# Expert slots of a token tower kernel taken in pairs on every engine

## The chip, the cores and the metric

The kernel runs on one core of a Trainium2 chip. The metric is the device time of one execution in microseconds (us), lower being better. The engines are named as in the profile: PE (TensorE; PEld are its weight loads), DVE (VectorE), ACT (ScalarE), POOL (GpSimd) and SP (SyncE, which here only issues DMAs). Each engine has a sequencer of its own that reads registers, waits for semaphores and hands work to the engine; its rows have a q (POOLq, SPq).

## The reference

64 sequences of 128 tokens of width 192 go through an attention layer with a feed-forward block, a second attention-like term, and a mixture of experts, in float32:

```python
h = _L0_tok_ref(x, ...)                                  # embedding, attention, feed-forward, norms
h = h + _L0_attn_ref(_layernorm(h), Wq, Wk, betas)
h = h + _L0_ffn_ref(_layernorm(h), router_w, w1, w2)     # 8 experts, the best 2 per token
...
    probs = softmax(flat @ router_w.T);  topk_probs, topk_idx = top_k(probs, 2)
    balance = (1 + 0.1 * (probs.sum(0) - 1) + 0.01)[topk_idx]
    balanced = topk_probs / balance;  balanced = balanced / balanced.sum(-1)
    outs = silu(flat @ w1[e].T) @ w2[e].T                # 192 -> 512 -> 192, for the chosen experts
    combined = (outs of the chosen two * balanced).sum(1)
```

## The kernel before

The kernel has two phases. The first, to about 1360 us, takes the 64 sequences as tiles of 128 tokens through everything up to the router. It writes h to `out` and scatters each token's normalized row, with its token number and its router weights, into a table `regions` in DRAM, once for each of its two experts. Each expert has its own region there, so its rows lie together. The change leaves this phase alone.

The second phase is the experts. It has 136 slots (`SLOTS`). A slot is 128 rows of one expert. Each slot j goes through these steps, and n = j % 4 (`U` = 4) chooses its buffers:

- SP, `load_rows` (L447): reads the row's place from a table, waits until the rows of slot j-4 have been transposed and its destinations copied (`dest_ready`), and loads 128 rows into `xr[n]`.
- PE, `rows_T` (L842): two transposes to PSUM. ACT, `evacuate_rows` (L1030): copies them to `xeT[n%2]`.
- DVE, `fetch_weights` (L1426): reads the expert's number into a register (L1429), multiplies the router weights (L1433, `prod`), copies the expert's first weights to `w1_now[n%2]` (L1436) and its second weights to `w2_now[n]` (L1440), adds up `prod` (L1443), copies the destinations out of `xr` to `dest[n]` (L1446), takes the reciprocal (L1448) and forms `share` (L1450). The copy to `dest[n]` waits until the scatter of slot j-4 has landed.
- PE, `up` (L850): four products of 128 contraction rows (L858) and four with the remaining 64 rows, placed in the upper or lower half of the array (L862). In float32 each product is two matmuls in the trace, so a slot has 8 and 8.
- ACT: SiLU of the result to `ehT` (L1043).
- PE, `down` (L867): four products with 192 columns (L875), 8 matmuls in the trace.
- DVE, `evacuate_results` (L1453): multiplies by `share` into `yo[n%2]` (L1459); it waits until the scatter of slot j-2, which read the same `yo`, has landed. It is called the evacuation below.
- POOL, `add_results` (L580): waits for `yo`, reads two numbers from a table (L584) that say how many scatters must have landed so that no two experts add to one row at once, writes a small tick (L593) and scatters 128 rows into `out` with an add (L595).

`slot_tiles` writes out the first and the last four slots and puts a hardware loop of 32 rounds with four slots each around the rest. The order is written by hand: at step j, PE does `up(j)`, `rows_T(j+1)`, `down(j-1)`; DVE the evacuation of j-2 and `fetch_weights(j+1)`; ACT the SiLU of j and `evacuate_rows(j+1)`. Each engine works through its own list in order.

Of the kernel before, what the change touches and what calls it, by code (L numbers as in the profile page):

```python
# [13 lines left out]
P = 128  # L14
T = 64
D = 192
# [30 lines left out]
def tower_kernel(nc, tok, emb, pe, ident, hmask, w_qkv, bqk, rows, wo, w1, b1, w2, wa, betas, wqk,  # L47
                 rw, m1, m2, tri, counts, tile_no, out, regions):
    ctx = ExitStack()
    with ctx:  # L50
# [130 lines left out]
        dest = [sb(f"dest{b}", [P, 1], U32) for b in range(U)]  # L181
        xr = probT[:].rearrange("p h n -> p (h n)")[:, 0:U * W].rearrange("p (b w) -> p b w", b=U)
        xeT = prob[:, 0:4, :].rearrange("p (s c) n -> p s (c n)", s=2)
        ehT = prob2[:, 0:8, :].rearrange("p (s m) n -> p s (m n)", s=2)
# [195 lines left out]
        def slot_tiles(eng, body):  # L380

            for n in range(U):
                body(0, n)
            with eng.Fori(1, SLOTS // U - 1) as g:
                for n in range(U):
                    body(g, n)
            for n in range(U):
                body(SLOTS // U - 1, n)

# [19 lines left out]
        def _(sp):  # L409
# [45 lines left out]
            slot_tiles(sp, load_rows)  # L455
# [5 lines left out]
        def _(pool):  # L461
# [138 lines left out]
            slot_tiles(pool, add_results)  # L600
# [3 lines left out]
        def _(pe_):  # L604
# [245 lines left out]
            def up(g, n):  # L850

# [5 lines left out]
                for m in range(EM):  # L857
                    pe_.matmul(ps[:, 2 * s + m % 2, m // 2 * P:(m // 2 + 1) * P], w1_now[:, s, m * P:(m + 1) * P],  # L858
                               xeT[:, s, m % 2 * P:(m % 2 + 1) * P], start=(m < 2), stop=False, skip_group_check=True)
                for m in range(EM):  # L860
# [6 lines left out]
            def down(g, n):  # L867
# [5 lines left out]
                for q in range(EM):  # L873
                    m = q % 2 * 2 + q // 2
                    mm = pe_.matmul(ps[:, 6 + n % 2, 0:D], ehT[:, n % 2, q * P:(q + 1) * P],  # L875
# [4 lines left out]
            def shifted_by(stage, g, n, back):  # L880

                g, n = g + (n - back) // U, (n - back) % U
                if not isinstance(g, int) or 0 <= g < SLOTS // U:
                    stage(g, n)
# [9 lines left out]
            slot_tiles(pe_, expert_step)  # L894
# [4 lines left out]
        def _(act):  # L899
# [137 lines left out]
            def expert_step(g, n):  # L1037

                j = U * g + n
                act.wait_ge(up_ps, j + 1)  # L1040
                if later(j - 1):
                    act.wait_ge(down_ps, j - 1)
                act.activation(ehT[:, n % 2, :].rearrange("p (b k) -> p b k", b=2),  # L1043
                               ps[:, 2 * (n % 2):2 * (n % 2) + 2, 0:2 * P], ACT.Silu).then_inc(eh_ready, 1)
                g, n = g + (n + 1) // U, (n + 1) % U
                if not isinstance(g, int) or g < SLOTS // U:
                    evacuate_rows(g, n)


# [8 lines left out]
            slot_tiles(act, expert_step)  # L1058
# [3 lines left out]
        def _(dve):  # L1062
# [363 lines left out]
            def fetch_weights(g, n):  # L1426

# [6 lines left out]
                if later(j - 1):  # L1434
                    dve.wait_ge(up_ps, j - 1)
# [162 lines left out]
```

## Time and profile before

| | |
|---|---|
| median of 3 runs | 1861.0 us (1860.18 to 1864.68) |
| the profiled execution | 1863.8 us, its span 1862.0 us |
| expert phase, evacuation of slot 6 to that of slot 132 | 1406.77 to 1845.08 us |
| in it: PE, DVE, ACT, POOL busy | 96%, 59%, 25%, 56% |
| PE's granted clock over the span, in it | 0.983, 1.00 |

A timeline row gives the start and the duration in microseconds, engine and line, what is written from what, how many instructions are merged, and in brackets the engine's idle time before and what ended it. Two matmuls overlap in the array, so the pace is read from their starts. The tool infers who ended a wait; where the engine's sequencer was itself at work until then, that is the cause.

### The profile page before, as it was taken

The numbers are of one execution on the slowest core, as the hardware profiler recorded it, in microseconds if no ns is written. First come the engines' busy times: TensorE is split into PE (matmuls) and PEld (weight loads), VectorE is DVE, ScalarE is ACT, GpSimd is POOL, SyncE is SP. The second block draws the span as 40 slices with busy tenths as digits, with TensorE's granted clock in tenths as the row PEclk, the third lists the DMA queues.
The fourth block names the chain that finished last, engine by engine and source line by source line (L and its number), as shares of the span: only waits on it lengthen the run. The fifth ranks groups of instructions, "written<-read, shape, count | busy, mean of one in ns | idle before, by whom it ended". The sixth has DMA issues, their size and how long they took to land.

```text
span 1862.0 us, 51545 instructions
## 1 busy us (share of the span) xinstructions
PE 1759.5 (94%) x17042; PEld 1501.7 (81%) x17042; DVE 1356.6 (73%) x4649; ACT 1111.0 (60%) x4626; POOL 978.1 (53%) x1313
## 2 busy tenths in 40 slices
PE   3899999999999999999999999999758999999997
PEld 2688888888888888888888888888657888888886
DVE  1588888888888888888888888887655555555564
ACT  1578778778778778777777777777512222222221
POOL 2345555555555555555554554554325555555555
PEclk9899999999999999999999999999879999999999
DMA  7000000000000000000000000000023334333333
GB/s 250 8 11 19 26 21 19 25 21 19 26 21 20 26 21 20 26 21 19 25 21 19 26 22 19 26 21 15 25 58 56 57 57 59 56 58 59 56 58 43
DMA packets 63808, 67.79 MB, mean 36 GB/s; under 512 B 9857, under 2 KB 59522, under 8 KB 63362
## 3 DMA queue, kind: packets, MB, share of 16 engines
q0 software_dynamic: 28800, 32.85, 10.8%
q1 hardware_dynamic: 34242, 32.05, 5.7%
q8 instruction: 112, 1.84, 0.4%
q14 instruction: 78, 0.64, 0.1%
q10 hardware_dynamic: 576, 0.41, 0.1%
HBM read 30.02 MB, written 35.27 MB: 35 GB/s over the span
## 4 chain that ended last, share of the span: by engine, by line
PE 69%; DMA 14%; POOL 5%; issue 4%; POOLq 4%; DVE 2%; ACT 1%; SPq 1%; DVEq 0%; ACTq 0%
DMA out<-prob,dest 13%; PE ps L660 10%; PE ps L645 10%; PE ps L721 7%; PE ps L706 5%; PE ps L686 3%; PE ps L785 3%; POOLq L584 3%; PE ps L710 3%; PE ps L771 3%; PE ps L776 2%; POOL out L595 2%; POOL ptick_sb L593 2%; PE ps L610 2%; PE ps L692 2%
## 5 line engine op out<-in xcount | busy, mean ns | idle before, releaser
L914 ACT ACTIVATE prob<-ps,nmax 128x128 f32<-128x128 f32 x1536 | 546.0, 406 | 19.8 <-DVE nmax L1109 19.8
L914 ACT ACTIVATION_READ_ACCUMULATOR prob<-ps,nmax 128x1 f32 x1536 | 379.1, 247 | 0.0
L1043 ACT ACTIVATE prob<-ps 128x512 f32<-128x512 f32 x136 | 81.3, 598 | 358.9 <-PE ps L862 358.9
L1109 DVE TENSOR_REDUCE nmax<-ps 128x8 f32<-128x1024 f32 (+1 forms) x256 | 242.4, 947 | 51.7 <-PE ps L645 51.6
L595 POOL DMA_INDIRECT out<-prob,dest x136 | 217.6, 1600 | 49.1 <-issue 46.4
L660 PE MATMUL ps<-id_sb,prob 128*128 128x128 f32 x1536 | 233.1, 283 | 9.5 <-DVE prob L1120 4.1
L660 PEld LDWEIGHTS ps<-id_sb,prob 128*128 128x128 f32 x1536 | 179.9, 144 | 49.6 <-issue 39.2
L496 POOL TENSOR_TENSOR sd<-mv,half_sb 128x1 f32<-128x1 f32 x64 | 35.3, 552 | 346.3 <-DVE mv L1175 346.3
L858 PE MATMUL ps<-prob,w_now 128*128 128x128 f32 x1088 | 152.6, 284 | 23.2 <-DVE w_now L1436 21.4
L858 PEld LDWEIGHTS ps<-prob,w_now 128*128 128x128 f32 x1088 | 136.5, 193 | 43.5 <-DVE w_now L1436 37.5
L1120 DVE TENSOR_TENSOR prob<-prob,rsum 128x1024 f32<-128x1024 f32 x128 | 158.9, 1242 | 4.2
L905 ACT ACTIVATE probT<-ps 128x512 f32<-128x512 f32 x192 | 110.6, 609 | 84.7 <-PE ps L660 84.7
L593 POOL TENSOR_TENSOR ptick_sb<-half_sb 128x1 f32<-128x1 f32 x136 | 46.1, 339 | 185.9 <-DMA out<-prob,dest 116.8
L721 PE MATMUL ps<-w_sb,hid 128*128 128x192 f32 x768 | 139.8, 332 | 0.0
L721 PEld LDWEIGHTS ps<-w_sb,hid 128*128 128x128 f32 x768 | 123.1, 190 | 7.1 <-issue 0.2
L905 ACT ACTIVATE prob2T<-ps 128x512 f32<-128x512 f32 x192 | 116.9, 609 | 15.6 <-PE ps L660 15.5
L955 ACT ACTIVATE hid<-ps,b_sb 128x128 f32<-128x128 f32 x192 | 56.7, 367 | 95.0 <-PE ps L712 95.0
L483 POOL TENSOR_TENSOR prob<-prob,rsum 128x512 f32<-128x512 f32 x64 | 66.6, 1041 | 84.3 <-DVE rsum L1133 84.3
L474 POOL TENSOR_TENSOR x<-xg,pe_sb 128x192 f32<-128x192 f32 x64 | 83.5, 1304 | 39.8 <-DMA xg<-in_emb,idx_sb 39.7
L706 PE MATMUL ps<-h1T_sb,w_sb 128*128 128x128 f32 x768 | 102.6, 283 | 0.0
L706 PEld LDWEIGHTS ps<-h1T_sb,w_sb 128*128 128x128 f32 x768 | 90.5, 191 | 12.5 <-issue 12.5
L862 PE MATMUL ps<-prob,w_now 64*128 64x128 f32 x1088 | 98.3, 300 | 0.0
(234 smaller groups left out, 4908.6 us busy)
## 6 DMA issues: line engine op xcount, KB each, us to landing
probT<-regions SPq DMA_DIRECT2D x136, 100.5 KB, 1.9
m_sb<-in_m SPq DMA_DIRECT2D x2, 3072.0 KB, 15.8
out<-h_ring SPq DMA_DIRECT2D x64, 96.0 KB, 1.6
out<-prob,dest POOLq DMA_INDIRECT x136
regions<-xs,slot POOLq DMA_INDIRECT x128
w_sb<-in_w SPq DMA_DIRECT2D x2, 576.0 KB
xg<-in_emb,idx_sb POOLq DMA_INDIRECT x64, 3.4
regions<-zero_rows SPq DMA_DIRECT2D x1, 804.0 KB, 5.0
```

Of the source, the lines that this page charges most:

```text
L474: pool.tensor_tensor(x[:], xg[:], pe_sb[:], ALU.add).then_inc(x_ready, 1)
L595: pool.indirect_dma_start(out, bass.IndirectOffsetOnAxis(ap=dest[n][:, 0:1], axis=0), yo[:, n % 2, :], None, compute_op=ALU.add).then_inc( ...
L645: mm = pe_.matmul(dst[:, o:o + RH * P], (q if m < 4 else mix)[rows, :], (k_lo if m < 4 else k_hi)[rows, :, :].rearrange("p h n -> p (h n)" ...
L660: mm = pe_.transpose(dst[:, n * P:(n + 1) * P], src[:, 4 * part + n, :], id_sb[:])
L706: pe_.matmul((FA if m < h else FB)[:, m % h * P:(m % h + 1) * P], w1_sb[:, m * P:(m + 1) * P], lo if m < h else hi, start=(m % h == 0), st ...
L721: mm = pe_.matmul(ZZ, hid[:, m, :], w2_sb[:, m, :], start=(m == 0), stop=(m == FM - 1))
L858: pe_.matmul(ps[:, 2 * s + m % 2, m // 2 * P:(m // 2 + 1) * P], w1_now[:, s, m * P:(m + 1) * P], xeT[:, s, m % 2 * P:(m % 2 + 1) * P], sta ...
L862: mm = pe_.matmul(ps[:, 2 * s + m % 2, m // 2 * P:(m // 2 + 1) * P], w1_now[r:r + DT, s, EI + m // 2 * P:EI + (m // 2 + 1) * P], xeT[r:r + ...
L905: return act.activation(dst, src, ACT.Copy)
L914: e = act.activation(dst[:, h, :], src[:, h * P:(h + 1) * P], ACT.Exp, bias=nm[:, h:h + 1], accum_out=ls[:, h:h + 1])
L1109: return dve.tensor_reduce(dst[:, h0:h1], src[:, h0 * P:h1 * P].rearrange("p (h n) -> p h n", n=P), AX.X, ALU.max, negate=True)
L1120: return dve.tensor_tensor(buf[:, h0:h1, :], buf[:, h0:h1, :], rs[:, h0:h1, None].broadcast_to([P, h1 - h0, P]), ALU.mult)
```

## The change

PE, DVE, ACT, POOL and SP now go through the slots in pairs (j, j+1), with two pairs in a round of the loop. PE does the 128-row products of both slots, then the 64-row remainders of both, the transposes of slots j+2 and j+3, and `down` of j-2 and j-1. DVE reads two expert numbers at once, forms `prod`, sums, reciprocals and shares of both with the two copies of second weights between them, reads the numbers of j+2 and j+3, copies their first weights, and then evacuates j-2, copies the destinations of j, evacuates j-1 and copies the destinations of j+1. `ehT` has four buffers where it had two. The setup copies the first weights of slots 0 and 1 before the small table work, and no longer slot 0's other steps.

```diff
-        def slot_tiles(eng, body):
+        def slot_pairs(eng, body):
-            for n in range(U):
+            for n in range(0, U, 2):
                 body(0, n)
...
-            def expert_step(g, n):
-                up(g, n)
-                shifted_by(rows_T, g, n, -1)
-                shifted_by(down, g, n, 1)
+            def expert_pair(g, n):
+                up_full(g, n)
+                up_full(g, n + 1)
+                up_rest(g, n)
+                up_rest(g, n + 1)
+                shifted_by(rows_T, g, n, -2)
+                shifted_by(rows_T, g, n + 1, -2)
+                shifted_by(down, g, n, 2)
+                shifted_by(down, g, n + 1, 2)
...
-                if later(j - 1):
-                    act.wait_ge(down_ps, j - 1)
-                act.activation(ehT[:, n % 2, :].rearrange("p (b k) -> p b k", b=2),
+                if later(g):
+                    act.wait_ge(down_ps, j - U + 1)
+                act.activation(ehT[n].rearrange("p (b k) -> p b k", b=2),
...
-            def expert_step(g, n):
-                shifted_by(evacuate_results, g, n, 2)
-                shifted_by(fetch_weights, g, n, -1)
+            def expert_pair(g, n):
+                now = numbers(g, n, 0, 2)
+                weigh(g, n)
+                weigh(g, n + 1)
+                total(g, n)
+                total(g, n + 1)
+                second_weights(g, n, now[0])
+                inverse(g, n)
+                inverse(g, n + 1)
+                second_weights(g, n + 1, now[1])
+                share_of(g, n, now[0])
+                share_of(g, n + 1, now[1])
+                ahead = numbers(g, n, -2, 2)
+                if ahead:
+                    shifted_by(lambda g, n: first_weights(g, n, ahead[0]), g, n, -2)
+                    shifted_by(lambda g, n: first_weights(g, n, ahead[1]), g, n + 1, -2)
                 shifted_by(evacuate_results, g, n, 2)
+                destination(g, n)
+                shifted_by(evacuate_results, g, n + 1, 2)
+                destination(g, n + 1)
...
-            fetch_weights(0, 0)
+            first = numbers(0, 0, 0, 2)
+            first_weights(0, 0, first[0])
+            first_weights(0, 1, first[1])
```

DVE, in the loop, before: the end of one `fetch_weights` with the wait for a scatter (`added0`) ahead of reciprocal and share, then the evacuation, then the next `fetch_weights`.

```order
L1443 TENSOR_REDUCE both<-prod 128x1 [waits prod_ready]
L1446 CAST dest2<-probT 128x1 [waits added0]
L1448 RECIPROCAL both<-both 128x1 [waits both_ready]
L1450 ISA [waits inverse_ready]
L1450 TENSOR_TENSOR share<-prod,both 128x1
L1459 TENSOR_SCALAR prob<-ps,share 128x192 [waits added0,share_ready,down_ps]
L1429 ISA
L1429 TENSOR_LOAD expert_tab
L1429 ISA x2
L1433 TENSOR_TENSOR prod<-probT,rinv 128x8 [waits yo_ready,xr_in3]
L1436 ISA [waits up_ps]
L1436 COPY w1_now<-m1_sb 128x768
```

DVE, in the loop, after: the last third of a pair. L1450 is the reading of the numbers, L1477 the first weights, L1498 the evacuation (it writes `yo`, a part of `prob`), L1490 the destinations.

```order
L1450 ISA
L1450 TENSOR_LOAD expert_tab
L1450 ISA x4
L1476 REGISTER_ALU
L1477 ISA [waits up_ps]
L1477 COPY w1_now<-m1_sb 128x768
L1477 ISA [waits up_ps]
L1477 COPY w1_now<-m1_sb 128x768
L1498 TENSOR_SCALAR prob<-ps,share 128x192 [waits added0,share_ready,down_ps]
L1490 CAST dest2<-probT 128x1 [waits added0]
L1498 TENSOR_SCALAR prob<-ps,share 128x192 [waits added1,share_ready,down_ps]
L1490 CAST dest3<-probT 128x1 [waits added1]
```

Reciprocal and share have left the place between the scatter's landing and the evacuation; all of the next pair's reading and copying now stands between the second evacuation of a pair and the first of the next.

PE, in the loop, one slot before (L858 with 128 rows, L862 with 64, L847 and L848 the transposes, L875 `down`):

```order
L875 MATMUL ps<-w2_sb,prob2 128x192 [waits yo_ready,eh_ready,w2_ready]
L875 MATMUL ps<-w2_sb,prob2 128x192 x3
L853 REGISTER_ALU
L858 MATMUL ps<-prob,w1_now 128x128 [waits eh_ready,xe_ready,w1_ready]
L858 MATMUL ps<-prob,w1_now 128x128 x3
L862 MATMUL ps<-prob,w1_now 128x128 x4
L847 MATMUL ps<-id_sb,probT 128x128 [waits xe_ready,xr_in3]
L848 MATMUL ps<-id_sb,probT 128x128
```

PE, in the loop, one pair after, up to the transposes (L872 with 128 rows, L879 with 64, L862 and L863 the transposes), ahead of the two `down`:

```order
L872 MATMUL ps<-prob,w1_now 128x128 [waits eh_ready,xe_ready,w1_ready]
L872 MATMUL ps<-prob,w1_now 128x128 x3
L867 REGISTER_ALU
L872 MATMUL ps<-prob,w1_now 128x128 [waits eh_ready,xe_ready,w1_ready]
L872 MATMUL ps<-prob,w1_now 128x128 x3
L879 MATMUL ps<-prob,w1_now 128x128 x8
L859 ISA
L861 ISA [waits xr_in0]
L862 MATMUL ps<-id_sb,probT 128x128 [waits xe_ready]
L863 MATMUL ps<-id_sb,probT 128x128
L862 MATMUL ps<-id_sb,probT 128x128 [waits xe_ready,xr_in1]
L863 MATMUL ps<-id_sb,probT 128x128
```

Two slots share one passage from 128 rows to 64 and back, where each had its own, and the transposes of a pair stand together before the two `down`.

## Rows read from the trace of the kernel before

**Rows 1.** Busy time by stretch: stretch, its length, then busy us of each engine

```profile
1406.00:1845.00 439.00, 420.65 (x3275) 371.32 (x3275) 258.47 (x1009) 109.60 (x252) 245.18 (x253) 1.00 0.38 57
```

**Rows 2.** Timeline of PE over one slot, from one slot's down to the next

```profile
1605.91 1.47 PE L875 MATMUL ps<-w_sb,prob 128*128 128x192 f32 x8
...
1607.21 1.05 PE L858 MATMUL ps<-prob,w_now 128*128 128x128 f32 x8
...
1608.19 0.71 PE L862 MATMUL ps<-prob,w_now 64*128 64x128 f32 x8
...
1609.12 1.47 PE L875 MATMUL ps<-rows_sb,prob 128*128 128x192 f32 x8
```

**Rows 3.** Groups of weight loads, 1400 to 1850 us: busy, mean ns, idle before, releaser

```profile
L858 PEld LDWEIGHTS ps<-prob,w_now 128*128 128x128 f32 x1024 | 126.9, 191 | 40.4 <-DVE w_now L1436 34.5 <-issue 5.1
...
L862 PEld LDWEIGHTS ps<-prob,w_now 64*128 64x128 f32 x1024 | 67.1, 186 | 15.4
```

**Rows 4.** Timeline of DVE and POOL through one round of four slots

```profile
1602.19 0.42 DVE L1459 TENSOR_SCALAR prob<-ps,share 128x192 f32<-128x192 f32 x1 [0.55 <-DVE share L1450]
...
1604.72 1.84 POOL L595 DMA_INDIRECT out<-prob,dest  x1 [0.36 <-issue]
...
1604.94 0.42 DVE L1459 TENSOR_SCALAR prob<-ps,share 128x192 f32<-128x192 f32 x1
...
1605.77 0.17 DVE L1433 TENSOR_TENSOR prod<-probT,rinv 128x8 f32<-128x8 f32 x1 [0.41 <-DVE prob L1459]
...
1605.91 0.56 DVE L1436 COPY w_now<-m_sb 128x768 f32 x1
...
1606.39 0.55 DVE L1440 COPY hid<-m_sb 128x768 f32 x1
...
1606.64 0.36 POOL L593 TENSOR_TENSOR ptick_sb<-half_sb 128x1 f32<-128x1 f32 x1
...
1607.30 1.56 POOL L595 DMA_INDIRECT out<-prob,dest  x1 [0.30 <-issue]
...
1608.51 0.15 DVE L1446 CAST dest<-probT 128x1 uint32<-128x1 f32 x1 [1.50 <-DMA out<-prob,dest]
...
1609.02 0.42 DVE L1459 TENSOR_SCALAR prob<-ps,share 128x192 f32<-128x192 f32 x1
...
1611.47 1.56 POOL L595 DMA_INDIRECT out<-prob,dest  x1 [0.40 <-issue]
...
1615.03 0.15 DVE L1446 CAST dest<-probT 128x1 uint32<-128x1 f32 x1 [1.11 <-DMA out<-prob,dest]
...
1616.11 0.42 DVE L1459 TENSOR_SCALAR prob<-ps,share 128x192 f32<-128x192 f32 x1 [0.55 <-DVE share L1450]
```

**Rows 5.** Chain that ended last, POOL's sequencer: start, duration, what

```profile
1602.73 0.53 POOLq L584
...
1603.29 0.15 POOLq L584
...
1603.51 0.15 POOLq L584
```

**Rows 6.** Timeline of DVE: evacuations of slots 6 and 132

```profile
1406.77 0.42 DVE L1459 TENSOR_SCALAR prob<-ps,share 128x192 f32<-128x192 f32 x1 [0.62 <-DVE share L1450]
...
1845.08 0.41 DVE L1459 TENSOR_SCALAR prob<-ps,share 128x192 f32<-128x192 f32 x1
```

**Rows 7.** The row loads of SP (L453), all 136

```profile
DMA to landing us min/median/max: 1.8/1.9/3.0
```

**Rows 8.** Timeline of POOL: scatters of slots 68 and 69

```profile
1625.40 1.56 POOL L595 DMA_INDIRECT out<-prob,dest  x1 [0.41 <-issue]
...
1629.77 1.56 POOL L595 DMA_INDIRECT out<-prob,dest  x1 [0.47 <-issue]
```

**Rows 9.** Timeline at the start of the expert phase

```profile
1370.64 1.27 DVE L1474 TENSOR_TENSOR w_sb<-w_sb,until 1x1088 f32<-1x1088 f32 x1
...
1375.88 2.08 PE L858 MATMUL ps<-prob,w_now 128*128 128x128 f32 x8 [1.66 <-DVE w_now L1436]
...
1381.95 0.42 DVE L1459 TENSOR_SCALAR prob<-ps,share 128x192 f32<-128x192 f32 x1 [2.84 <-PE ps L875]
```

More of the change, by code:

```diff
@@ L878, in down @@
                 mm.then_inc(down_ps, 1)
[L880 to L884, printed above, removed]
-            def expert_step(g, n):
-                up(g, n)
-                shifted_by(rows_T, g, n, -1)
-                shifted_by(down, g, n, 1)
+            def expert_pair(g, n):
[7 more added lines that the diff above has]
+                shifted_by(down, g, n + 1, 2)
             rows_T(0, 0)
-            slot_tiles(pe_, expert_step)
+            rows_T(0, 1)
+            slot_pairs(pe_, expert_pair)
+            down(SLOTS // U - 1, U - 2)
             down(SLOTS // U - 1, U - 1)
@@ L1424, in _, with numbers, weigh @@
             dve.wait_ge(rinv_ready, 1)
-            def fetch_weights(g, n):
+            def numbers(g, n, back, count):
+                g, n = g + (n - back) // U, (n - back) % U
+                if isinstance(g, int):
+                    if g >= SLOTS // U:
+                        return None
+                    count = min(count, SLOTS - U * g - n)
+                return nc.values_load_multi_w_load_instructions(
+                    expert_tab[0:1, bass.ds(U * g + n, count)], engines=(mybir.EngineType.DVE,), min_val=0, max_val=E - 1)[1]
+            def weigh(g, n):
                 j = U * g + n
-                e = dve.value_load(expert_tab[0:1, bass.ds(j, 1)], min_val=0, max_val=E - 1)
                 dve.wait_ge(xr_in[n], 16 * (g + 1))
@@ L1433, in fetch_weights, with total, inverse, share_of @@
                 dve.tensor_tensor(prod[:, n, :], xr[:, n, D + 1:W], rinv[:], ALU.mult).then_inc(prod_ready, 1)
+            def total(g, n):
+                dve.wait_ge(prod_ready, U * g + n + 1)
+                dve.tensor_reduce(both[:, n:n + 1], prod[:, n, :], AX.X, ALU.add).then_inc(both_ready, 1)
+            def inverse(g, n):
+                dve.wait_ge(both_ready, U * g + n + 1)
+                dve.reciprocal(both[:, n:n + 1], both[:, n:n + 1]).then_inc(inverse_ready, 1)
+            def share_of(g, n, e):
+                dve.wait_ge(inverse_ready, U * g + n + 1)
+                dve.tensor_tensor(share[:, n:n + 1], prod[:, n, bass.ds(e, 1)], both[:, n:n + 1],
+                                  ALU.mult).then_inc(share_ready, 1)
+            def first_weights(g, n, e):
+                j = U * g + n
                 if later(j - 1):
@@ L1441, in fetch_weights, with destination @@
                                 ).then_inc(w2_ready, 1)
-                dve.wait_ge(prod_ready, j + 1)
-                dve.tensor_reduce(both[:, n:n + 1], prod[:, n, :], AX.X, ALU.add).then_inc(both_ready, 1)
+            def destination(g, n):
                 if later(g):
@@ L1446, in fetch_weights @@
                 dve.tensor_copy(dest[n][:], xr[:, n, D:D + 1]).then_inc(dest_ready, 1)
-                dve.wait_ge(both_ready, j + 1)
-                dve.reciprocal(both[:, n:n + 1], both[:, n:n + 1]).then_inc(inverse_ready, 1)
-                dve.wait_ge(inverse_ready, j + 1)
-                dve.tensor_tensor(share[:, n:n + 1], prod[:, n, bass.ds(e, 1)], both[:, n:n + 1],
-                                  ALU.mult).then_inc(share_ready, 1)
             def evacuate_results(g, n):
```

48 lines of the change are left out of this document (31 added, 17 removed).

## The prediction

> **What bounds the kernel now.** I read the busy times first, to see which engine looks full; then PE's timeline, for the pace it could keep; then the timelines of DVE and POOL side by side, for the ring of waits that repeats. Only the expert phase is touched. From the evacuation of slot 6 to that of slot 132 it takes 438.3 us [rows 6], 3.48 us a slot, or 6.96 us for two.
>
> PE is busy for 420.65 of 439 us [rows 1] and looks like the bound. Its own pace says otherwise: from one `down` to the next, with no wait between, the starts lie 3.21 us apart (1605.91 to 1609.12, [rows 2]), 6.42 us for two slots. The other 0.27 us a slot is waiting, and the weight loads of L858 show for what: DVE's copy of the first weights [rows 3]. DVE in turn waits for scatters. Follow one round of four slots in [rows 4]: evacuation 1602.19; its scatter L595 starts 2.53 us later, at 1604.72; it has landed at 1608.51, when the destination copy L1446 runs; the evacuation of the slot after next, which needs the same `yo`, follows at 1609.02. Its scatter starts 2.45 later, at 1611.47, has landed by 1615.03, and the next evacuation but one runs at 1616.11. That is a ring through `yo`'s two buffers: 2.53 + 4.30 + 2.45 + 4.64 = 13.92 us for four slots, or 3.48 a slot, which is the measured pace. So the ring of scatters sets the pace, with PE only 8% behind it. In the ring, from landing to evacuation, lie 0.51 us of destination copy, reciprocal and share, and 1.08 us where the loop's branch stands between share and evacuation (1615.03 to 1616.11); the branch is thus worth 0.55 every four slots.
>
> The profile often says that POOL's tick L593 waited for a scatter. In the stretch read here POOL's sequencer was reading its two numbers until just before [rows 5], so I count 2.45 us from evacuation to scatter as POOL's own work, not as a wait.
>
> **The change part by part.** Call a pair's two evacuations y and z.
>
> *PE's order.* The passage to 64 rows leaves the weight loads idle for 15.4 us in 128 slots, 0.12 us each [rows 3]. The 8 matmuls of L862 and the way back take from 1608.19 on; compared with the even pitch of L858 (0.98 us for 8 with the passage at its end, 1607.21 to 1608.19, [rows 2]) I put the way back at the same size or a little more, so a passage there and back costs 0.24 to 0.33 us. Half of them go, 0.24 to 0.33 us a pair, and PE's floor falls from 6.42 to about 6.1 to 6.2. The page "TensorEngine Tiling (Array Packing)" of the Trainium skill, section Key Properties, says that changing the tiling mode drains TensorE; the idle weight loads agree with it. PE isn't the bound, though, so this alone gives nothing.
>
> *What leaves the old ring.* Evacuation y now waits straight for the scatter two slots before, with share long done. The ring of one `yo` buffer is 2.45 (evacuation to scatter) + 3.6 (scatter to landing: 1611.47 to 1615.03 is 3.56, 1604.72 to 1608.51 is 3.79, [rows 4]) = 6.05 us a pair. Taken alone it would be below PE's floor.
>
> *What the new order adds.* After evacuation z, which waits for z's own scatter of the pair before, DVE must do the whole list of the next pair before it can evacuate y again. Call this time S. From starts in [rows 4]:
> - From evacuation to the first `prod` 0.83 us, for one number (1604.94 to 1605.77). A second number costs about 0.22 more (1603.29 to 1603.51, [rows 5]), and the destination copy in front some 0.1: 1.15.
> - The second `prod` and two sums, each of which waits for the result before it, to the first copy of second weights: about 0.55, an estimate from the 0.14 us between `prod` and copy (1605.77 to 1605.91) taken four times.
> - A copy has a pitch of 0.48 (1605.91 to 1606.39). The copies of second weights with the reciprocals between take 0.63, and shares and the next reading of two numbers come after: the sequencer can begin it only when the shares are handed over, about 1.05 after the first copy began, and it takes about 1.05 more. First weights therefore begin 2.1 after the second weights did.
> - Two copies of first weights: 0.95. Half of the branch's 0.55 a pair: 0.27.
>
> S = 1.15 + 0.55 + 2.1 + 0.95 + 0.27 = 5.0 us. Its range is 4.5 (the second reading hidden behind the copies) to 5.6 (each wait of the small steps 0.1 dearer).
>
> This closes a new ring over two pairs: y evacuated, y's scatter starts (2.45), z's scatter starts after it on POOL (2.5), z lands (3.6), z of the next pair is evacuated, DVE's list (5.0), y evacuated. POOL's pace between two scatters: 1.84 busy, tick 0.08 later, 0.66 to the next, 2.58 in all [rows 4]; with the shorter 1.56 it would be 2.30; a tick that meets a copy could make it 2.75. I take 2.5. Sum: 2.45 + 2.5 + 3.6 + 5.0 = 13.55 us for two pairs, 6.78 a pair against 6.96. Over 63 pairs that is 427 instead of 438.3 us: 11 us gained.
>
> *Destinations at the end.* The row load of a slot waits for the destination copy of the slot four before. That copy used to come three steps ahead of the transposes; now that of z's turn comes just ahead of the transposes of the next pair. From evacuation z: 0.36 to the copy, 0.15 for it, 0.2 for SP (an estimate, no row of its own), 1.9 to landing [rows 7], 0.1 to PE, 0.28 for a slot's transposes (1608.84 to 1609.12 by [rows 2]: what is left of 3.21 after 1.30, 0.98 and 0.65), 1.5 for `down` y, 0.1 to evacuation y: 4.6 us, 0.4 less than S. So it is hidden by DVE's list, and PE will be seen to wait for these loads, at no cost. If S were 4.5, this 4.6 would stand in its place; with a load of 3.0 us, the slowest of the 136, it costs 0.7 once.
>
> *Experts' borders.* The first slot of an expert may scatter only when all before it have landed. Slot 69's scatter starts 4.37 after that of 68 [rows 8]. Where such a slot comes second in a pair it breaks into the 2.5 of the new ring with 1.87; before, it delayed no later evacuation of the ring visibly, since 4.3 us lay between its neighbours anyway. Three such places lie in this stretch. Between nothing and 5.6 us; I take 3.6, as the ring of the other buffer catches a part.
>
> *The start.* PE waited for first weights until 1375.88, since DVE did the tables from 1370.64 on; the first evacuation came at 1381.95 [rows 9]. Now both first weights come before the tables, but `down(0)` comes only after the second pair's products. PE must do about four slots' products and two pairs of transposes first, at a clock that is low in places here. Between -0.5 and +4.5 us; I take 2.
>
> *POOL, SP and ACT.* They only write their steps in twos, in the same order. SiLU no longer waits for `down` of two slots before; ACT is busy 25% of the time, so nothing comes of it.
>
> Sum against the profiled execution of 1863.8: -11.2 + 3.6 + 2 = -5.6, 1858. The median of the runs, 1861.0, is 2.8 below that execution, so the forecast is 1855.4 to be compared with it, rounded to 1856 us.
>
> **The rivals.**
> 1. *The ring is shorter.* DVE's sequencer is seen to run ahead of the engine during long copies (copy to copy at 0.48 for 0.56 of work), so it may hide more of its readings. The load ring then puts the end at 4.6, and with POOL's pace 2.3 the ring is 2.4 + 2.3 + 3.55 + 4.6 = 12.85, 6.43 a pair: 33 us gained, and with the least for start and borders about 1830; the middle of this case is 1840. Against it: each evacuation now is followed by a full 0.41 us of idle DVE while it reads a single number.
> 2. *PE is the bound after all.* Then only passages count, and the phase falls to 6.2 a pair: 48 us gained, 1817 with borders and start. The 96% speak for it, the waits for weights against.
> 3. *Slower: POOL and DVE block each other.* L595 took 1.84 us where DVE's two copies ran beside it and 1.56 where they did not [rows 4]. Now four such copies a pair stand in the S that runs beside y's scatter, z's tick and z's scatter. If y's scatter takes 0.28 more, the tick 0.3 and z's 0.2, the ring is 14.3 or 7.17 a pair: 13 us lost, with borders and start 1880. It decides from 0.2 us of blocking a ring on, for 13.74 is where the gain is eaten up. The page "SBUF — State Buffer" of the Trainium skill, section "SBUF: two separate sides", says that a fp32 copy of VectorE within SBUF locks GpSimd out of a shared port, so that it can't write the descriptors of its own DMAs; the 1.84 against 1.56 agree. A longer S of 5.6 gives the same result by another way, 1875 to 1880.
>
> **How the numbers follow.** The forecast's case (6.65 to 6.9 a pair) has 0.45 and gives 1847 to 1863; rival 1 has 0.17, rival 2 0.05, rival 3 with a longer S 0.33. A measurement of this kernel can tell about 0.3%, 5.6 us, from no change: faster means below 1855.4, slower above 1866.6. Of the forecast's case half lies below 1855.4: 0.23 + 0.17 + 0.05 = 0.45 faster. Within: 0.22 and 0.05 of rival 3, 0.27. Slower 0.28. The range runs from inside rival 1 to inside rival 3: 1832 to 1884. Faster and slower hold most of it together, so the likeliest case's own range stands beside: 1847 to 1863.
>
> **What would show it.** Right: evacuations of y about 6.8 us apart, z 1.7 after y; z released by the landing of a scatter, y following DVE's copies of first weights without idle time; from evacuation z to the next y 5.0 us; the second transposes of a pair waiting on row loads by up to 1 us; PE busy about 91%. Rival 1: less than 4.7 from z to y. Rival 2: PE without waits, 6.2 a pair. Rival 3: L595 above 1.8 in most places, ticks above 0.5, two scatters of a pair 2.8 apart. The prediction is wrong in kind if y, too, waits for a landing, or if PE waits for first weights at each pair.

## The result and the profile after

| | before | after |
|---|---|---|
| median, us | 1861.76 (1860.18 to 1864.68, 4 runs) | 1869.99 (1869.49 to 1870.91, 4 runs) |
| profiled execution, us | 1863.8 | 1870.21 |
| last matmul ahead of the slots at | 1357.38 | 1355.49 |
| first evacuation at | 1381.95 | 1379.57 |
| evacuation of slot 6 at | 1406.77 | 1404.52 |
| evacuation of slot 132 at | 1845.08 | 1851.10 |
| slot 6 to slot 132 | 438.31 | 446.58 |

The change made the kernel slower by 0.44%: the ratio is 1.0044, with a 95% interval of 1.0029 to 1.0059. The forecast was 1856 us, so its range held the time and its sign was wrong. Of the 6.4 us between the two profiled executions, the 126 slots from 6 to 132 cost 8.27 and 0.4 lies behind them. Ahead of slot 6 the changed kernel is 2.25 ahead, but 1.89 of that was there before the first slot, in the phase that the change leaves alone. PE's last matmul ahead of the slots, before and after:

```profile
1357.38 0.60 PE L835 MATMUL ps<-imp,ones_sb 128*128 128x8 f32 x2 [1.94 <-DVE imp L1292]
...
1355.49 0.60 PE L850 MATMUL ps<-imp,ones_sb 128*128 128x8 f32 x2 [1.93 <-DVE imp L1310]
```

This start lies anywhere from 1354.37 to 1357.33 in the traces of the ten experiments, so it is no gain of the change. From this matmul to the evacuation of slot 6 it is 49.39 us before and 49.03 after.

Busy time of the changed kernel by stretch, the columns as in [rows 1]:

```profile
1406.00:1845.00 439.00, 396.92 (x3211) 365.25 (x3210) 239.15 (x991) 113.83 (x248) 231.01 (x248) 0.98 0.37 57
```

PE has become idler: 396.92 us of 439 in place of 420.65 [rows 1], 90%. The granted clock is no longer 1.00 over the stretch, but 0.98; where it fell comes below. The pace of PE between waits did improve. Timeline of PE in the changed kernel, one pair to the next (L872 are the 128-row products of two slots, L879 their 64-row remainders, L862 a transpose):

```profile
1555.39 1.95 PE L872 MATMUL ps<-prob,w_now 128*128 128x128 f32 x16
...
1557.27 1.16 PE L879 MATMUL ps<-prob,w_now 64*128 64x128 f32 x16
...
1559.35 0.33 PE L862 MATMUL ps<-id_sb,probT 128*128 128x128 f32 x1 [0.54 <-DMA probT<-regions]
...
1562.35 1.95 PE L872 MATMUL ps<-prob,w_now 128*128 128x128 f32 x16
```

The next pair starts 6.96 us after this one; only 0.54 of that is seen as waiting, at the transposes, for a row load. PE no longer waits for the first weights at L872 in this stretch. What the others wait for, in the view of waits of the changed kernel from 1406 to 1845 us (waiting instruction, releaser: total us, count, longest):

```profile
DVE prob L1498 <- DMA out<-prob,dest: 60.5, 60, 3.1
...
PE ps L862 <- DMA probT<-regions: 41.1, 58, 3.4
```

So one of the two evacuations (L1498) of nearly every pair still waits for a scatter, as the ring of the prediction has it. One pass of this ring, DVE and POOL in the changed kernel, in the order of time (L1458 `prod`, L1484 second weights, L1477 first weights, L604 the tick, L606 the scatter):

```profile
1554.91 0.40 DVE L1498 TENSOR_SCALAR prob<-ps,share 128x192 f32<-128x192 f32 x1
...
1557.34 1.56 POOL L606 DMA_INDIRECT out<-prob,dest  x1 [0.48 <-DVE prob L1498]
...
1558.50 0.63 POOL L604 TENSOR_TENSOR ptick_sb<-half_sb 128x1 f32<-128x1 f32 x1
...
1559.29 1.83 POOL L606 DMA_INDIRECT out<-prob,dest  x1 [0.16 <-issue]
...
1563.21 0.42 DVE L1498 TENSOR_SCALAR prob<-ps,share 128x192 f32<-128x192 f32 x1 [0.38 <-DMA out<-prob,dest]
1564.49 0.28 DVE L1458 TENSOR_TENSOR prod<-probT,rinv 128x8 f32<-128x8 f32 x2 [0.80 <-DVE prob L1498]
...
1564.97 0.56 DVE L1484 COPY hid<-m_sb 128x768 f32 x1
...
1567.44 1.36 DVE L1477 COPY w_now<-m_sb 128x768 f32 x2 [1.01 <-issue]
...
1568.71 0.40 DVE L1498 TENSOR_SCALAR prob<-ps,share 128x192 f32<-128x192 f32 x1
```

Read it as the prediction's sum, with y and z for the two evacuations of a pair: y evacuated at 1554.91, its scatter starts 2.43 later, the scatter of z 1.95 after that, z's next evacuation follows the landing at 1563.21 (3.92), and DVE's list takes 5.50 before y comes again: 13.80 us for two pairs. The median of all rounds from slot 6 on, from the starts of their evacuations, is 13.79; before it is 13.93. The ring is the right one, and in the median it is only 0.14 us shorter than the old one.

Steady rounds would thus have saved 0.14 x 31.5 = 4.4 us. But 31.5 rounds at 13.79 make 434.4 us, and the stretch took 446.6. The other 12.2 lie in rounds that took longer. Slots 6 to 8 took 10.10 in place of 6.9, the round from slot 68 took 16.78, that from 76 took 16.98 (6.93, 13.93 and 13.71 before): 3.2 + 3.0 + 3.2 = 9.4 us at three places. The remaining 2.8 is found, in the main, in the rounds from 16, 32, 60 and 112, which took 14.4 to 14.6. There POOL begins the scatter of slot 17, 33, 60 or 113 only 0.8 to 1.4 us after its tick has ended, where 0.16 to 0.49 is usual. For slot 113:

```profile
1785.37 0.65 POOL L604 TENSOR_TENSOR ptick_sb<-half_sb 128x1 f32<-128x1 f32 x1
...
1787.39 1.56 POOL L606 DMA_INDIRECT out<-prob,dest  x1 [1.37 <-issue]
```

The kernel before has the same four late scatters, 0.9 to 1.5 us after their ticks, and its rounds there took 14.0 to 14.7. What holds them back is open.

The round from slot 68 in the changed kernel's timeline, where slot 69 is the first of an expert:

```profile
1627.10 1.57 POOL L606 DMA_INDIRECT out<-prob,dest  x1 [0.48 <-DVE prob L1498]
...
1630.78 0.18 POOL L604 TENSOR_TENSOR ptick_sb<-half_sb 128x1 f32<-128x1 f32 x1 [2.11 <-DMA out<-prob,dest]
1631.43 1.72 POOL L606 DMA_INDIRECT out<-prob,dest  x1 [0.47 <-issue]
...
1635.55 0.42 DVE L1498 TENSOR_SCALAR prob<-ps,share 128x192 f32<-128x192 f32 x1 [2.98 <-DMA out<-prob,dest]
1635.89 0.14 DVE L1490 CAST dest<-probT 128x1 uint32<-128x1 f32 x1
1636.26 6.23 SPq L460 DMA_DIRECT2D probT<-regions  x2
...
1638.48 0.33 PE L862 MATMUL ps<-id_sb,probT 128*128 128x128 f32 x1 [2.95 <-DMA probT<-regions]
...
1638.76 2.65 PE L892 MATMUL ps<-w_sb,prob 128*128 128x192 f32 x8
...
1641.44 0.42 DVE L1498 TENSOR_SCALAR prob<-ps,share 128x192 f32<-128x192 f32 x1 [0.63 <-PE ps L892]
```

Slot 69's scatter waits for the landing of 68 and starts 4.33 us after it. Two slots on, the evacuation of 71 waits 2.98 us for it. Behind that evacuation, in DVE's list, stands the destination copy of slot 73 (L1490), and on this copy the row load of slot 77 waits on SP (L460, issued at 1636.26). PE therefore stood still for 2.95 us at the transposes of that slot. What this did to its clock, by stretches of PE alone (length, busy us, granted clock, DMA share, GB/s):

```profile
1636.00:1638.40 2.40, 0.00 (x0) 1.00 0.54 84
1638.40:1641.20 2.80, 2.72 (x11) 0.59 0.34 35
1641.20:1643.00 1.80, 1.80 (x9) 0.70 0.00 0
```

PE had been without a matmul for 2.95 us, and its granted clock fell from 1.00 to 0.59, near the lower of TensorE's two levels (1.2 and 2.4 GHz), and the first `down` (L892) took 2.65 us where it takes 1.47 in [rows 2]. The evacuation of 72 then waited for PE, not for a scatter. The place after slot 5 looks alike: PE waited 3.37 us there, and its clock stood at 0.50 afterwards.

### The profile page after: what moved, and what is told of

Read it like the earlier page. It is cut to its first block, busy times and chain, and to the rows that moved or that the text cites. A ratio compares the mean times of both kernels' runs of the same rounds, so it can differ in the third digit from the quotient of the medians.

```text
span 1868.2 us, 51815 instructions
## 1 busy us (share of the span) xinstructions
PE 1740.6 (93%) x17042; PEld 1501.6 (80%) x17042; DVE 1338.3 (72%) x4649; ACT 1114.0 (60%) x4626; POOL 967.6 (52%) x1313
## 4 chain that ended last, share of the span: by engine, by line
PE 70%; DMA 10%; issue 6%; DVE 4%; POOLq 3%; DVEq 3%; POOL 2%; ACT 1%; SPq 1%; ACTq 0%
PE ps L675 10%; PE ps L660 9%; DMA out<-prob,dest 9%; PE ps L736 7%; PE ps L721 5%; PE ps L701 3%; PE ps L800 3%; PE ps L725 3%; PE ps L786 3%; POOLq L595 3%; PE ps L791 2%; DVEq L1450 2%; PE ps L625 2%; PE ps L707 2%; PE ps L708 2%
## 5 line engine op out<-in xcount | busy, mean ns | idle before, releaser
L1058 ACT ACTIVATE prob<-ps 128x512 f32<-128x512 f32 x102 | 60.8, 596 | 328.4 <-PE ps L879 264.4
L606 POOL DMA_INDIRECT out<-prob,dest x136 | 222.1, 1633 | 50.3 <-issue 35.1
L604 POOL TENSOR_TENSOR ptick_sb<-half_sb 128x1 f32<-128x1 f32 x136 | 55.9, 411 | 202.8 <-DVE prob L1498 102.9
L872 PE MATMUL ps<-prob,w_now 128*128 128x128 f32 x1088 | 134.2, 277 | 0.3 <-DVE w_now L1477 0.3
L872 PEld LDWEIGHTS ps<-prob,w_now 128*128 128x128 f32 x1088 | 132.0, 194 | 0.6 <-DVE w_now L1477 0.5
L1477 DVE COPY w_now<-m_sb 128x768 f32 x136 | 76.6, 605 | 71.7 <-issue 69.9
L921 ACT ACTIVATE prob2T<-ps 128x512 f32<-128x512 f32 x192 | 116.8, 609 | 15.8 <-PE ps L675 15.7
L1498 DVE TENSOR_SCALAR prob<-ps,share 128x192 f32<-128x192 f32 x136 | 56.1, 413 | 87.7 <-DMA out<-prob,dest 77.9
```

The source lines that it names most:

```text
L606: pool.indirect_dma_start(out, bass.IndirectOffsetOnAxis(ap=dest[n][:, 0:1], axis=0), yo[:, n % 2, :], None, compute_op=ALU.add).then_inc( ...
L921: return act.activation(dst, src, ACT.Copy)
L1477: dve.tensor_copy(w1_now[:, n % 2, :], m1_sb[:, bass.ds(e, 1), :].rearrange("p a k -> p (a k)")).then_inc(w1_ready, 1)
```

## The experiments

The theory (A in the expectations): the time is set by the ring of the prediction, scatters through two `yo` buffers plus DVE's list, and what the change loses, it loses where a scatter comes late. Its rivals are that PE or its tiling passages set the time, that POOL is blocked by DVE's copies, or that the row loads behind the destination copies do it all. The first three runs lengthen the ring, cut the row loads off it, and open it in the changed kernel; the fourth gives the kernel before four buffers alone.

### One more reading in DVE's list

```diff
                 now = numbers(g, n, 0, 2)
+                numbers(g, n, 0, 1)
                 weigh(g, n)
```

> The changed kernel with one more reading of one expert number, unused, in DVE's list of each pair; in the trace of before such a reading keeps DVE idle for 0.4 us and takes 0.8 us of its sequencer. Theory A (a ring over two pairs: first evacuation, two scatters, landing, second evacuation, DVE's whole list): half of what is added to the list shows in each pair, 0.3 to 0.4 us, so 20 to 27 us in 68 pairs, about 1890 to 1897 us. Rival B (DVE's list has slack, and the time comes from POOL, the scatters or PE alone): 1870 us, no change. Rival C (DVE's work in series is the bound itself): the whole 0.6 to 0.8 us a pair, 1910 to 1925 us.

Measured: 1889.92 us (1889.53 to 1890.49), ratio to before 1.0145 (1.013 to 1.0161), which is 19.9 more than the changed kernel and at the lower edge of the 1890 to 1897 that the theory expected. Timeline of DVE in this kernel, evacuation z, `prod`, and evacuation y of the next pair:

```profile
1561.45 0.42 DVE L1498 TENSOR_SCALAR prob<-ps,share 128x192 f32<-128x192 f32 x1 [1.47 <-DMA out<-prob,dest]
...
1563.96 0.29 DVE L1458 TENSOR_TENSOR prod<-probT,rinv 128x8 f32<-128x8 f32 x2 [2.03 <-issue]
...
1568.09 0.41 DVE L1498 TENSOR_SCALAR prob<-ps,share 128x192 f32<-128x192 f32 x1
```

Between the same two evacuations lie 6.64 us here; over all pairs the mean of this time is 6.12, against 5.59 in the changed kernel. The stretch from slot 6 to 132 grew by 17.9 us, 0.57 a round, for 0.53 more in the list. What is added to DVE's list comes back once per round, in full: the list lies on the ring.

### Row loads freed from the destination copies

A copy right behind `weigh` stages the destinations; the row load waits for it alone.

```diff
+            def stage_ids(g, n):
+                if later(g):
+                    dve.wait_ge(dest_ready, j - U + 1)
+                dve.tensor_copy(staged[n][:], xr[:, n, D:D + 1]).then_inc(staged_ready, 1)
...
-                dve.tensor_copy(dest[n][:], xr[:, n, D:D + 1]).then_inc(dest_ready, 1)
+                dve.tensor_copy(dest[n][:], staged[n][:]).then_inc(dest_ready, 1)
...
-                    sp.wait_ge(dest_ready, j - U + 1)
+                    sp.wait_ge(staged_ready, j - U + 1)
```

> The changed kernel with the row numbers copied twice: out of the loaded rows right after the weighing, into a small tile, and from there to the scatter's destinations where the change copies them. The row load of four slots later then waits only for the first copy and no longer for a landing. Theory A (at an expert's border the late landing holds back the destination copy, so the row load, so PE, which then also falls to the lower clock): PE no longer waits for row loads, the rounds of four slots at slots 68 and 76, which take 16.8 and 17.0 us in the changed kernel, fall to about 15.5, and the first round (19.3) falls too, 4 to 6 us in all; the two small copies lengthen DVE's list by 0.1 to 0.2 us, which gives 3 to 7 us back. Sum 1866 to 1873 us; the rounds decide, not the sum. Rival B (a border costs so much because DVE's list stands behind the late landing, and the row load has no part in it): those rounds stay at 16.8 to 17 us, and the time rises by 3 to 7 us.

Measured: 1868.46 us (1866.1 to 1870.9), ratio 1.0036 (1.0025 to 1.0046). The round from slot 68 fell from 16.78 to 15.93, that from 76 from 16.98 to 15.89, and the one from 4 from 19.31 to 18.07; about 15.5 had been expected for the first two. Timeline of this kernel, the evacuation of slot 71, PE's `down` of slot 72 (L894), the next pair's 128-row products (L874) and the evacuation of 72:

```profile
1633.22 0.42 DVE L1507 TENSOR_SCALAR prob<-ps,share 128x192 f32<-128x192 f32 x1 [2.69 <-DMA out<-prob,dest]
1633.30 1.47 PE L894 MATMUL ps<-w_sb,prob 128*128 128x192 f32 x8
...
1638.18 2.99 PE L874 MATMUL ps<-prob,w_now 128*128 128x128 f32 x16 [2.12 <-DVE w_now L1479]
...
1638.43 0.41 DVE L1507 TENSOR_SCALAR prob<-ps,share 128x192 f32<-128x192 f32 x1
```

PE no longer stops for the row load and `down` takes its 1.47, so the evacuation of 72 waits for nothing but DVE's list. PE stops later, 2.12 us for the first weights, and its next products take 2.99 us instead of 1.95, but the round behind, from slot 72, takes 13.99. What is left of the border, 15.93 - 13.98 = 1.95 us, is the late scatter in the ring. So of the some 3.1 us that these two borders each cost the changed kernel, 1.0 to 1.3 come through row load and clock and 1.9 to 2.0 through the ring. At the third place, slots 6 to 8 take 8.38 instead of 10.10. Yet the whole gained only 1.5 us, since the median round grew by 0.19, to 13.98. The list has two small copies more, and its median went from 5.60 to 5.71; that from z's scatter to the evacuation behind its landing went from 3.74 to 3.85, which is not explained. PE now also waits for first weights, as the waits of this kernel from 1406 to 1845 us show.

```profile
PE ps L874 <- DVE w_now L1479: 43.5, 39, 2.1
```

### The changed kernel with the ring opened

On top of the last one, `yo` gets four buffers, the evacuation no longer waits for a scatter, and POOL does, before its own step:

```diff
-        yo = prob[:, 4:7, :].rearrange("p h n -> p (h n)").rearrange("p (s d) -> p s d", s=2)
+        yo = sb("yo", [P, U, D])
...
+                if later(g):
+                    pool.wait_ge(added[n % 2], 32 * g + 16 * (n // 2))
                 pool.wait_ge(yo_ready, j + 1)
...
-                if later(j - 1):
-                    dve.wait_ge(added[n % 2], 32 * g + 16 * (n // 2))
-                dve.tensor_scalar(yo[:, n % 2, :], ps[:, 6 + n % 2, 0:D], share[:, n:n + 1], None,
+                dve.tensor_scalar(yo[:, n, :], ps[:, 6 + n % 2, 0:D], share[:, n:n + 1], None,
```

The copy to `dest[n]` stands right ahead of its evacuation and waits for POOL's step of the slot four before.

> The changed kernel with four result buffers instead of two, and the staged row numbers. The evacuations no longer wait for a landing; POOL waits for the scatter two slots back before it issues. Theory A (the ring of scatters through the two result buffers sets the pace, PE right behind it): PE's own pace of about 6.15 us a pair, with DVE's 6.0 of work in series beside it, becomes the bound, 6.2 to 6.4 us a pair, and borders are covered: 1820 to 1832 us. Rival B (DVE's work in series or POOL's pace is what holds a pair at 6.84 us): not below 1860 us. Rival C (row loads): PE waits for them and the time stays above 1850 us.

Measured: 1803.46 us (1801.34 to 1804.69), ratio 0.9679 (0.9664 to 0.9694), faster than the 1820 to 1832 that the theory expected. The stretch from slot 6 to 132 takes 382.64 us, 6.06 us mostly for a pair (12.12 a round). Busy time of PE alone in this kernel:

```profile
1410.00:1780.00 370.00, 370.00 (x3171) 1.00 0.44 66
```

PE has no gap and full clock: it is the bound, a little below the floor that the prediction put at 6.1 to 6.2. The rounds from 68 and 76 still take 13.0, but 11.3 and 11.6 follow: work done ahead catches the late scatter up.

### The kernel before with four buffers alone

```diff
-                if later(j - 1):
-                    dve.wait_ge(added[n % 2], 32 * g + 16 * (n // 2))
-                dve.tensor_scalar(yo[:, n % 2, :], ps[:, 6 + n % 2, 0:D], share[:, n:n + 1], None,
+                if later(g):
+                    dve.wait_ge(added[n % 2], 32 * g + 16 * (n // 2 - 1))
+                dve.tensor_scalar(yo[:, n, :], ps[:, 6 + n % 2, 0:D], share[:, n:n + 1], None,
```

> The kernel before with four result buffers instead of two and nothing else; its destination copy still waits for the scatter four slots back, ahead of reciprocal, share and the next evacuation. Theory A (in the kernel before, the destination copy is a second link of the same ring, and closes it without the buffers): 1859 to 1863 us, no change. Rival B (the two result buffers alone make the ring): PE becomes the bound at 3.25 to 3.3 us a slot, 1833 to 1842 us.

Measured: 1860.49 us (1858.32 to 1862.4), ratio 0.9987 (0.9978 to 0.9996), no change that matters. Waits of this kernel from 1406 to 1845 us:

```profile
DVE dest L1446 <- DMA out<-yo,dest: 85.5, 89, 1.9
```

The ring closes through a second link, the wait of the destination copy, which stands in DVE's list ahead of the evacuations. (The kernel before shows it with 82.4 us.) Buffers for `yo` alone open nothing.

### One reading of four numbers per pair

```diff
-                now = numbers(g, n, 0, 2)
+                now = numbers(g, n, 0, 4)
+                ahead = now[2:4]
...
-                ahead = numbers(g, n, -2, 2)
```

> The changed kernel with one reading of four expert numbers at the head of DVE's list instead of two readings of two. The head grows by two more numbers, about 0.5 us; the idle time of about 1.0 us ahead of the first weights, in which DVE's sequencer does the second reading, should go. Theory A (DVE's list is half of the two-pair ring): the list is 0.3 to 0.5 us shorter, half of it shows in each pair, 10 to 16 us off: 1854 to 1860 us. Rival B (the list isn't on the ring): 1870 us.

Measured: 1861.5 us (1857.87 to 1867.07, 11 runs), ratio 0.9996 (0.9987 to 1.0005): just outside the expected 1854 to 1860, 8.5 below the changed kernel, and level with the one before. The mean time from evacuation z to the next y fell from 5.59 to 5.09. Timeline of DVE in this kernel:

```profile
1562.51 0.27 DVE L1458 TENSOR_TENSOR prod<-probT,rinv 128x8 f32<-128x8 f32 x2 [1.88 <-issue]
...
1564.23 1.01 DVE L1477 COPY w_now<-m_sb 128x768 f32 x2
1565.16 0.41 DVE L1498 TENSOR_SCALAR prob<-ps,share 128x192 f32<-128x192 f32 x1
```

First weights come 1.72 us after `prod`, without idle time, where it was 2.95 (1564.49 to 1567.44). The second reading is what the list had too much; 31.5 rounds at 0.50 less would be 15.8 us, and 7.1 of the stretch arrived. Part of the rest went into another term of the ring: the two scatters of a pair now start 2.24 us apart in the median, where it was 1.96.

### Staging and one reading together

The edits of the second and the fifth run.

> The staged row numbers and the one reading together. Theory A: the rounds at slots 68 and 76 fall by 0.9 to 1.1 us each as with the staging alone, the list by the 0.3 to 0.5 us of the one reading less 0.1 to 0.2 for the small copies: 1854 to 1862 us. Rival B (with a shorter list the row loads become the bound in each pair, so that only staging lets the gain through): 5 us or more below the kernel with one reading alone.

Measured: 1866.35 us (1863.79 to 1872.1), ratio 1.0028 (1.0015 to 1.0041). Both theories missed: it is 4.9 us slower than one reading alone. In the terms of the ring, DVE's list takes 5.32 us on average where one reading alone has 5.09, and the scatters of a pair start 2.37 apart in the median where it has 2.24. Waits of this kernel from 1406 to 1845 us:

```profile
PE ps L874 <- DVE w_now L1479: 42.7, 31, 3.2
```

Most rounds take either some 13.4 or some 14.2 us, and PE waits for first weights in about every other pair (31 times). Why the two edits together give back what one reading alone had gained is open.

### The tiling passages, in the closed and in the open ring

```diff
                 up_full(g, n)
-                up_full(g, n + 1)
                 up_rest(g, n)
+                up_full(g, n + 1)
                 up_rest(g, n + 1)
```

> The changed kernel with PE's order within a pair undone in one point: 128-row products and 64-row remainder of the first slot, then those of the second, so two passages between the row modes a pair as in the kernel before. PE's floor rises by 0.25 to 0.3 us a pair. Theory A (PE waits in each pair and isn't the bound): 1868 to 1872 us, no change; PE's wait for row loads gets shorter by what the second passage takes. Rival B (PE's pace reaches the ring, through the row loads and the down products): 8 to 18 us slower, 1878 to 1888 us.

In the changed kernel this measures 1870.16 us (1869.99 to 1872.45), ratio 1.0044 (1.0031 to 1.0058), the same time. The passages were paid out of PE's waiting, in the waits of this kernel:

```profile
PE ps L862 <- DMA probT<-regions: 17.0, 29, 2.9
```

(41.1 in the changed kernel.) The same edit where PE is the bound, in the opened version:

> The kernel with four result buffers with the same undoing. There PE is busy without a break and is the bound. Theory A (a passage from 128 to 64 rows and back costs PE 0.24 to 0.33 us): that much in each of 68 pairs, 16 to 22 us slower than with the grouping (1803.5): 1820 to 1826 us. Rival B (the passage is free, as weight loads overlap): 1803 to 1806 us.

Measured: 1825.95 us (1825.65 to 1826.45), ratio 0.9804 (0.9789 to 0.9819), 22.5 more than with the products grouped, or 0.33 us for each of the 68 passages there and back that it adds (over the stretch from slot 6 to 132 it is 24.2 us for 63, 0.38 us each). PE's timeline in this kernel:

```profile
1601.99 1.05 PE L876 MATMUL ps<-prob,w_now 128*128 128x128 f32 x8
...
1603.62 1.16 PE L876 MATMUL ps<-prob,w_now 128*128 128x128 f32 x8
...
1605.36 0.33 PE L866 MATMUL ps<-id_sb,probT 128*128 128x128 f32 x1
```

From the first L876 to the transpose lie 3.37 us. The same stretch in the opened version, with the products grouped, takes 2.97, which is 0.40 less:

```profile
1553.56 1.95 PE L876 MATMUL ps<-prob,w_now 128*128 128x128 f32 x16
1555.43 1.16 PE L883 MATMUL ps<-prob,w_now 64*128 64x128 f32 x16
1556.53 0.33 PE L866 MATMUL ps<-id_sb,probT 128*128 128x128 f32 x1
```
The page "TensorEngine Tiling (Array Packing)" of the Trainium skill, section Key Properties, has TensorE drain when the tiling mode changes; this pair of runs agrees, with 0.33 to 0.40 us there and back.

### Single slots with the ring opened

The kernel before, slot by slot, with the staging, the four buffers and POOL's wait of the opened version.

> The kernel before, slot by slot, with the ring opened in both its links: four result buffers, and row numbers staged so that the destination copy stands ahead of the evacuation and no longer ahead of reciprocal and share; POOL waits for the scatter two slots back. Theory A (the ring set the pace before, and PE's 3.21 us a slot is next; the passages alone are then worth what pairs gain): PE becomes the bound at 3.2 to 3.3 us a slot, 1826 to 1840 us; the pairs with four buffers are faster by 22 to 35 us. Rival B (in single slots something else, DVE's 2.6 us of series work with its waits, keeps the pace at 3.4): above 1845 us.

Measured: 1822.78 us (1822.11 to 1824.61), ratio 0.9782 (0.9766 to 0.9798). Timeline of PE in this kernel, the first 128-row products of a slot and of the next:

```profile
1601.69 1.05 PE L862 MATMUL ps<-prob,w_now 128*128 128x128 f32 x8
...
1604.90 1.05 PE L862 MATMUL ps<-prob,w_now 128*128 128x128 f32 x8
```

3.21 us a slot, exactly the pace without waits in [rows 2], and 12.83 for nearly every round; the whole is below the expected 1826 to 1840. Opening the ring is worth 41 us without any pairs (1863.52 to 1822.78); pairs then add 19.3, a little below the expected 22 to 35.

### The opened version with one reading

> The four result buffers in pairs together with the one reading of four numbers. Theory A (PE is the bound there, DVE's list has slack): 1800 to 1804 us, no change against 1803.5. Rival B (DVE's series work still holds PE now and then): 5 to 10 us faster.

Measured: 1804.38 us (1801.46 to 1804.81), ratio 0.9682 (0.9666 to 0.9698), the same as without. The edit worth 8.5 us in the closed ring is worth nothing where DVE's list is not on the path.

## Why the prediction was wrong

Two of its terms failed above all: DVE's list S, put at 5.0 us, took 5.59, and the experts' borders, put at 3.6 us, took 9.4. Step by step, in its own order:

- **The bound before**: right, a ring of scatters with PE 8% behind it. But the two `yo` buffers, which the prediction names for it, are only one of its two links; four of them alone changed nothing. The single-slot version with the ring open runs at the 3.21 us that the prediction read as PE's own pace.
- **PE's order gives nothing while the ring is closed**: right (ungrouped, the same time). The price of a passage was put somewhat low, 0.24 to 0.33 us, where two runs show 0.33 to 0.40. PE was busy 90% for the 91% forecast.
- **The new ring**: right in its parts and their order, 13.80 for 13.55 us. That the sum came out so close is partly luck, for three of the four terms were off and one of them the other way. Scatter to scatter took 1.95 where 2.5 was taken; landing took 3.92 where 3.6 was; DVE's list took 5.50 in this pass, 5.59 on average, where 5.0 was taken. That is the upper end of its own range. Of the 0.50 missing in this pass, 0.37 lie in one step, "First weights therefore begin 2.1 after the second weights did": it took 2.47 (1564.97 to 1567.44). The others took 1.28, 0.48 and 1.27 for 1.15, 0.55 and 1.22. Steady rounds gained 4.4 us instead of 11.2: 6.8 us of the miss.
- **Experts' borders**: this is the term that failed most. Forecast +3.6, at most 5.6; the rounds beyond the median cost 12.2 us, 9.4 of them at the three borders (before, these cost nothing seen) and 2.8 where a scatter begins late behind its tick, a term that the prediction did not have. "The ring of the other buffer catches a part" was false: those at slots 68 and 76 pass on 1.9 to 2.0 us each in the staged version, all of the 1.87 that was reckoned. Another 1.0 to 1.3 each comes from "Destinations at the end ... at no cost". That step was worked out for a landing in time. It held 0.4 us in hand against DVE's list, and a scatter that is 2 us late goes through evacuation, destination copy and row load into PE, whose clock then falls.
- **The start**: forecast +2, measured -0.36 from the last matmul ahead of the slots to the evacuation of slot 6; the other 1.89 of the 2.25 are the first phase's. The products of slots 0 and 1 begin together at 1367.76; before, those of slot 0 began at 1370.40, and it is those of slot 1 that waited until 1375.88 [rows 9]. The first rows also landed 0.87 us sooner behind that matmul, for which no cause is known. From PE's first transposes (1369.11 and 1366.35) to slot 6, pairs cost 0.5 us. Timeline of the changed kernel:

```profile
1367.76 3.63 PE L872 MATMUL ps<-prob,w_now 128*128 128x128 f32 x16
...
1379.57 0.42 DVE L1498 TENSOR_SCALAR prob<-ps,share 128x192 f32<-128x192 f32 x1 [1.35 <-PE ps L892]
```

- **Rival 3** gave the right sign by the wrong way. Its signs were scatters above 1.8 us and two of a pair 2.8 apart. Of the scatter instructions and ticks of the whole changed kernel, the groups say (count, busy us, mean ns, idle before):

```profile
L606 POOL DMA_INDIRECT out<-prob,dest x136 | 222.1, 1633 | 50.3 <-issue 35.1
...
L604 POOL TENSOR_TENSOR ptick_sb<-half_sb 128x1 f32<-128x1 f32 x136 | 55.9, 411 | 202.8 <-DVE prob L1498 102.9
```

The longer scatters are there, 1.83 us beside 1.56 in the rows above, and z's scatter takes 1.7 us or more in 30 of the 63 pairs, y's in 4 of 64. But the mean is 1.63 us, and the pace of the two scatters came out faster than forecast. The sign "ticks above 0.5" was met by z's tick in 55 of 63 pairs and means something else: it begins 0.40 us before y's scatter ends (1558.50 against 1558.90) and ends 0.23 behind it. In about a dozen pairs, where DVE's copies run right then, it ends 0.4 to 0.5 us behind it, and the scatters start 2.1 to 2.5 us apart instead of 1.95. Its other half, a list of 5.6, came true, but scatters that follow each other 0.55 us sooner made up for it, and the steady round was still no longer than before. The page "SBUF — State Buffer" of the Trainium skill, section "SBUF: two separate sides", on which this rival drew, has a fp32 copy of VectorE keep GpSimd from its descriptors. The single rows agree with it only in part: 1.83 us for a scatter beside two copies (from 1559.29), but 1.56 for another beside two (from 1564.88), where it was one of the copies that took longer, 0.72 us for 0.54.

The sum of the misses, on the profiled execution: ring 6.8, borders and late rounds 12.7 - 3.6 = 9.1 (12.7 is 8.27 + 4.4; it is above the 12.2 because 31.5 median rounds of the kernel before make 0.5 more than its 438.31), start -0.36 - 2 = -2.4, first phase -1.9, the end 0.4, together 12.0; forecast -5.6, measured +6.4. That the border wait itself is the origin was not tried: without it two experts could add to one row at once. It rests on the timeline and on the staged version. Open, too, is why the scatters of slots 17, 33, 60 and 113 begin late; the staged version has them at the same slots, with rounds of 14.3 to 14.9. So are the two kinds of rounds in the sixth run.

## What to carry to other kernels

Look for the ring of waits before reordering work, and open all its links: here more buffers alone, and pairs alone, gave nothing or a loss, while buffers with the destination copy's wait moved gave 2.2%, and pairs on top of them another 1.1%. Batching on an engine whose list lies in a latency ring puts the whole list of the batch between landing and next start, so count the list's reads of registers first. And price the rare late event apart from the steady round: follow it down each list behind the instruction that waits, to the next load and to the engine that then stands still.

## What the runs showed of the hardware

- The tick of the second scatter begins while the first scatter instruction still runs (1558.50, with 1557.34 + 1.56 = 1558.90) and ends 0.23 us behind it, and the second scatter starts 1.95 us after the first; the prediction had taken 2.5 from [rows 4], where 2.58 lay between them.
- PE's granted clock fell to 0.59 after 2.95 us without a matmul, and 8 matmuls of 192 columns took 2.65 us in place of 1.47; in the opened version, where PE never paused from 1410 to 1780 us, it stayed at 1.00.
- Reading numbers from a table into DVE's registers is expensive beside its small operations: one extra reading of a single number made the list 0.53 us longer, and folding two readings into one made it 0.50 shorter.
